# A conv pre-activation kernel: the tail's queue of stores and loads, one behind the other or in turns of seven

**Trace summary.** How to read it: one execution, slowest core, us unless ns; L and a number is a source line. 1 busy time by engine, 2 the same in 40 slices (tenths; PEclk the granted TensorE clock), 3 DMA queues, 4 the chain that set the end, 5 groups by cost and what they waited for, 6 DMA issues and landing times. The chain is left out here.

```text
span 767.4 us, 10202 instructions; the slowest of 8 cores (761.8 to 767.4 us)
## 1 busy us (share of the span) xinstructions
PE 562.1 (73%) x3953; PEld 524.3 (68%) x3953; DVE 575.0 (75%) x731; ACT 474.5 (62%) x499; POOL 304.3 (40%) x251
## 2 busy tenths in 40 slices
PE   6999949999999878688687877787878779600000
PEld 5899848888889877677686877776867778600000
DVE  0000057877777699999999999999999999999741
ACT  0000020000003899999999979999999999896900
POOL 2000000700002765675767566757677676210000
PEclk9999969999999999999999899999999999955555
DMA  7899101444410556787868756868678676999998
GB/s 220 216 281 293 35 0 59 161 164 150 134 46 29 112 134 141 159 162 140 171 139 172 157 120 131 175 137 176 141 158 172 138 141 107 206 274 328 323 329 319
DMA packets 46528, 127.61 MB, mean 166 GB/s; under 512 B 5232, under 2 KB 21648, under 8 KB 44432
## 3 DMA queue, kind: packets, MB, share of 16 engines
q0 software_dynamic: 12960, 47.19, 34.0%
q1 hardware_dynamic: 33520, 79.77, 32.7%
HBM read 48.31 MB, written 46.14 MB: 123 GB/s over the span
## 5 line engine op out<-in xcount | busy, mean ns | idle before, releaser
L556 PE MATMUL region<-band,t 128*128 128x128 f32 x2504 | 316.0, 283 | 82.7 <-POOL t L403 25.5
L556 PEld LDWEIGHTS region<-band,t 128*128 128x128 f32 x2504 | 298.6, 197 | 96.0 <-issue 42.5
L688 ACT ACTIVATE logs<-region 128x1024 f32<-128x1024 f32 x64 | 62.4, 1031 | 118.3 <-PE region L571 113.3
L523 PE MATMUL region<-logs 128*128 128x256 f32 x512 | 110.9, 379 | 0.0
L523 PEld LDWEIGHTS region<-logs 128*128 128x128 f32 x512 | 97.1, 190 | 13.1
L467 PE MATMUL region<-big 128*128 128x257 f32 x256 | 79.5, 392 | 7.2 <-DMA big<-in_xw 7.2
L415 POOL TENSOR_TENSOR logs<-logs 128x1024 f32<-128x1024 f32 x32 | 65.2, 2038 | 23.0 <-DVE logs L1223 22.8
L688 ACT ACTIVATE region<-region 128x1024 f32<-128x1024 f32 x64 | 66.0, 1031 | 12.2 <-PE region L556 12.2
L1101 DVE TENSOR_TENSOR logs<-logs 128x1024 f32<-128x1024 f32 x32 | 51.9, 1623 | 14.3 <-ACT logs L735 14.3
L1011 DVE CUSTOM_DVE_ANT_0 big<-region,logs 128x512 f32<-128x512 f32 x61 | 42.1, 690 | 22.3 <-PE region L523 22.3
L421 POOL DMA_DIRECT2D logs<-logs x31 | 27.4, 883 | 78.6 <-ACT logs L700 78.6
(11 more groups left out here) (194 smaller groups left out, 1062.4 us busy)
## 6 DMA issues: line engine op xcount, KB each, us to landing
logs<-logs POOLq DMA_DIRECT2D x62, 512.0 KB, 4.7
out<-big SPq DMA_DIRECT2D x60, 512.0 KB, 8.5
logs<-in_xc SPq DMA_DIRECT2D x16, 1024.0 KB, 4.8
big<-in_xw SPq DMA_DIRECT2D x15, 1024.0 KB, 14.2
out<-logs POOLq DMA_DIRECT2D x28, 512.0 KB, 8.5
t<-out SPq DMA_DIRECT2D x20, 512.0 KB, 15.7
logs<-out SPq DMA_DIRECT2D x8, 512.0 KB, 16.4
big<-in_xw SPq DMA_DIRECT2D x2, 256.0 KB, 3.0
```

What stands on the lines that cost most here:

```text
L523: ins = t.matmul(by_row[:, :, r, :], xt[:, n % XT_RING, at + r, jh, :], weights[:, jh, :], start=(jh == 0), stop=(jh == 1))
L556: ins = t.matmul(dst[:, j * W:(j + 1) * W], part, band[:, k, :], start=(part is parts[0]), stop=(part is parts[-1]))
L688: a.activation(dst[:, :], src[:, :], ACT.Ln, bias=EPS, scale=scale).then_inc(logged[k], 1)
```

**Timings so far.**

| what | value |
| --- | --- |
| median of 3 runs | 769.35 us (765.86 to 792.65) |
| the profiled execution | 769.37 us, span 767.4 us on its slowest core |
| busy: PE / VectorE / ScalarE / GpSimd | 562.1 / 575.0 / 474.5 / 304.3 us |
| gate's argument ready (L1135) | 670.05 us |
| store of unit 0 issued (L285) | 673.82 us |
| last load issued (L273) | 734.66 us |
| last add (L1193) | 752.12 us, 1.22 us long |
| last four stores issued from (L298) | 753.75 us |
| stores `out<-big`, median from issue to landing in 680 to 767.4 us | 14.4 us |
| loads `t<-out` / `logs<-out`, the same | 17.9 / 17.4 us |

**Reference program.**

```python
x = x + _L0_conv_ref(_gn(x), L0_conv_gamma)     # channel attention: softmax(v^T v), residual
x = x + _L1_conv_ref(_gn(x), ...)

def _L1_conv_ref(x, ...):
    x = (x - xmin) / (xmax - xmin + EPS)
    measures = jnp.stack([_box_sum(x, k) for k in (2, 4, 8, 16)], axis=-1)
    log_m = jnp.log(measures + EPS)
    alphas = ...                                 # slope of log_m over the log of the scale
    squeeze = alphas.mean(axis=(1, 2))           # over all pixels
    excite = jax.nn.sigmoid(jax.nn.relu(squeeze @ w1 + b1) @ w2 + b2)
    sim = (a * b).sum(-1) / (norm(a) * norm(b) + EPS)
    x = x * excite[:, None, None, :]
    return sim * jax.nn.sigmoid(alpha_norm) + (1.0 - sim) * x
```

**Patch.** The queue's order of work in the tail is changed; the engines' instructions and the bytes are the same. Units 0 to 27 are taken in four groups of seven. Of a group, seven stores are issued, each behind its add. Then the queue waits until the first five of them have landed and issues the seven loads of the next group. Before the next group's stores it waits until the first five of those loads have landed. The loads of units 0 to 6 stand where they stood. The stores of a group count on two semaphores, five on one and two on the other.

```diff
-            for u in range(LATE):
-                sp.wait_ge(added, u + 1)
-                sp.dma_start(out_unit[u // CHUNKS, u % CHUNKS], slot[:, u, :]).then_inc(out_stored, 16)
-
-                if u == 0:
-                    sp.wait_ge(curve_ready, UNITS)
-                    load_back(5)
-                if u == 2:
-                    sp.wait_ge(rest_summed[0], 16 * CHUNKS)
-                    load_back(6)
-                if u + len(back) < LATE:
-                    load_back(u + len(back))
+
+            burst = len(back)
+            for first_of in range(0, LATE, burst):
+                if first_of:
+                    sp.wait_ge(loaded[burst - 3], 16 * (first_of // burst + 1))
+                for u in range(first_of, first_of + burst):
+                    sp.wait_ge(added, u + 1)
+                    sp.dma_start(out_unit[u // CHUNKS, u % CHUNKS], slot[:, u, :]
+                                 ).then_inc(out_stored if u - first_of < burst - 2 else rest_stored, 16)
+
+                    if u == 0:
+                        sp.wait_ge(curve_ready, UNITS)
+                        load_back(5)
+                    if u == 2:
+                        sp.wait_ge(rest_summed[0], 16 * CHUNKS)
+                        load_back(6)
+                if first_of + burst < LATE:
+                    sp.wait_ge(out_stored, 16 * (burst - 2) * (first_of // burst + 1))
+                    for u in range(first_of + burst, first_of + 2 * burst):
+                        load_back(u)
             for k in range(UNITS - LATE):
...
-            sp.wait_ge(out_stored, 16 * LATE)
+            sp.wait_ge(out_stored, 16 * (burst - 2) * (LATE // burst))
+            sp.wait_ge(rest_stored, 16 * 2 * (LATE // burst))
             sp.wait_ge(late_stored, 16 * (UNITS - LATE))
```

More of the change, by code:

```diff
@@ L176, in mk_conv_preact @@
         gated_by_act, added = sem("gated_by_act"), sem("added")
-        out_stored = sem("out_stored")
+        out_stored, rest_stored = sem("out_stored"), sem("rest_stored")
         pool_own = sem("pool_own")
```

**Effect.** Slower: a run takes 1.2% more time than it did.

With the change the kernel takes 776.56 us (median, 774.72 to 777.66) against 768.1 us before in the same comparison: ratio 1.0119, 95% interval 1.0099 to 1.0139, a loss of 8.5 us by the medians and of about 9 us by the ratio. One of the four runs before, and one of a later experiment, ran in a slower state of the chip (792.65 and 812.13 us); the ratios compare the other runs. The profiled execution took 777.66 us with a span of 775.6 us on core 7.

What follows compares the result with a forecast made beforehand. DMA engines bound the tail: store 13 at 717.5 us, then 48 us of transfers, about 2 us of start and 2 us for turns end the span near 770 us, median 772 us; 8 times in 10 between 763 and 782.

Steps and rivals of the forecast that it cites:

- a stall of 5 us at the first refill: At add 7, load 7 waits for store 6: VectorE stalls about 5 us, add 13 moves from 711.01 to about 716 us.
- the tail is bound by the DMA engines: In the tail, the DMA share is full at 316 to 326 GB/s with loads and stores mixed; VectorE waits for loads.
- a short queue's landing time: At load 7, a 512 KB load on a short queue lands in about 3.6 us, about 5 us behind a store.
- the payback by a better rate: From 717.5 us, sorted transfers take 1.46 us, not 1.61 us mixed, paying back most of the lost lookahead, not all.
- 33 transfers of 512 KB at 1.46 us: From 717.5 us, 14 loads and about 19 stores remain: 48 us, if loads alone run at the stores' rate.
- The turn term: After 717.5 us, 2 us for turns that the two transfers left in flight do not cover.
- The rival in which turns cost 3 to 4 us each and the rate stays mixed: In the tail, neighbouring cores take other turns, keeping the rate mixed: about 780 us; no chance of its own given.

**Why the prediction had the direction right and the size wrong.**

The main cause of the loss: the tail lives on full DMA engines, and the change issues the next seven loads only when VectorE has used up every sum in SBUF, so that the DMA engines run short of work at the turns, and the kernel takes 776.56 in place of 768.1 us. From the gate's argument to the end, in the mean of the cores, the engines were busy for about as long as before, but idle for 11.0 us in place of 3.6 us. In every variant that was run the length of this stretch and the idle time differ from before by the same amount, to within 0.7 us. (One profiled execution of each; busy time is the DMA share times the length. A turn is the point where the queue goes from one group's stores to the next group's loads; the two waits on landings are those for five landed stores and for five landed loads that the change puts there.)

| mean of 8 cores, gate's argument to end | us | DMA share | DMA engines busy, us | idle, us |
| --- | --- | --- | --- | --- |
| before | 97.8 | 0.964 | 94.2 | 3.6 |
| the change | 104.7 | 0.895 | 93.7 | 11.0 |
| the change without both waits on landings | 104.3 | 0.901 | 94.0 | 10.3 |
| the change without the wait for landed loads | 104.4 | 0.896 | 93.6 | 10.8 |
| the change with its first turn undone | 99.7 | 0.940 | 93.7 | 6.0 |
| turns of four, no waits on landings | 98.3 | 0.965 | 94.9 | 3.4 |
| the kernel before with the first turn alone | 102.0 | 0.924 | 94.2 | 7.8 |

With only the first of the three turns undone the kernel took 770.44 us; with only that turn added to the kernel before, 771.69 against 767.01 us. With both waits on landings taken out and the order kept it took 776.12 us, so the waits are not the cause.

The prediction said 772 us, 2.65 us above the median it had, by a stall of 5 us at the first refill, most of which a better rate would pay back. Point by point:

- That the tail is bound by the DMA engines, and that the first refill would stall VectorE, was right. The stall was sized at 5 us and measured 5.4 to 7.9 us by core; the add of unit 13 moved by 6.7 us in the mean, where 5 were forecast. The estimate had a short queue's landing time, 3.6 us and about 5 us behind a store; with seven loads issued together the first needed 6.1 to 7.3 us from its issue to its use on the slowest core.
- The step that failed is the payback by a better rate. From the add of unit 13 to the end the prediction allowed 54 us (716 to 770): 33 transfers of 512 KB at 1.46 us, as if loads alone ran at the rate of stores alone, 4 us for start and turns, and the add itself. Measured, the mean of the cores is 57.0 us, and it was 56.8 us before: no payback. The count was right, 17.39 MB or 33.2 transfers. By the DMA share the engines were busy for 51.8 us of this, 1.56 us for each transfer; before, the same working gives 1.57 us. So sorting into turns brought no rate, and 33 x 0.10 = 3.3 us of the forecast were not there.
- Stores, nearly alone, did run as assumed or better: on the slowest core 390 GB/s or 1.34 us each for 8 us, and 363 GB/s or 1.44 us over 16 us near the end. Loads, nearly alone, did not: at the second and third turn, whose 14 loads the sum counted, 328 GB/s in the mean of the cores (from 5 us behind the issue of a turn's first load to the next store), or 1.60 us each. That is about the rate of loads and stores mixed before, 316 to 326 GB/s.
- The turn term took two transfers left in flight to cover all but 2 us. From 5 us ahead of a group's last add to the next group's first, the DMA engines were idle for 3.7, 2.9 and 1.3 us at the three turns (mean of the cores), so the last two came to about 4 us.
- The rival in which turns cost 3 to 4 us each and the rate stays mixed, for 780 us, came nearer, in the time and in what the traces show. Its reason for the rate, neighbouring cores in different turns, was not tested.
- No term was set for the spread of the cores. Over eight runs of the kernel before, taken beside the variants, and the four of the change, the mean span of the cores rose by 7.0 us (763.0 to 770.0), and the slowest core stood 4.4 us behind that mean in place of 2.5 us.

Why the first turn costs most: until the add of unit 13, VectorE's other work paces the adds, and before the change the DMA engines used that time to load ahead at 304 to 324 GB/s. With the first turn alone added to the kernel before, they had 0.58 of a full share for 10 us at that point, at 158 GB/s, and of the 6.7 us at the add of unit 13 4.2 us were left at the end. Counted from the gate's argument, the later turns push the first add of their group out by another 5 to 7 us too, but within the group the seven sums come close together and most of it is taken back; undoing the first turn leaves only 2.9 us of the loss, with the second and third turn's waits of 5 to 10 us still standing.

Open: turns of four kept the DMA engines full and still took 770.66 against 767.51 us. Over all runs the mean span of the cores is then 765.8 against 763.0 us, while the slowest core stands no farther behind it (2.7 against 2.5 us). The profiled execution, the fastest of its four at 768.83 us, has only 0.6 us of this between gate and end, so its trace does not say where the rest goes. Why the rate of loads alone differs so much from core to core is open as well.

**What to carry to other kernels.**

Where a queue of loads and stores is the bound, ask of a reordering first how many transfers are issued and unlanded at its worst moment, since a refill issued when the last buffer is used costs its whole way from issue to first use (6.1 to 7.3 us here), and time that the DMA engines stand empty early was got back only in part (2.5 of 6.7 us with the first turn alone). A wait of a compute engine for loads is not the measure of this: without waits on landings VectorE waited 21.6 us for loads in turns of four and 25.6 us in turns of seven, but the DMA engines were idle for 3.4 and 10.3 us, and the kernel in turns of four was 5.5 us faster. The rate of stores alone (360 to 390 GB/s here) did not hold for loads alone (328 GB/s in the mean of the cores); take the rate of a direction from a stretch of that direction, and on more than one core.

**What the runs showed of the hardware that was not expected.**

- A full DMA share does not mean a full rate: 694 to 704 us, nearly only loads, showed a share of 0.98 at 256 GB/s, and 732 to 740 us, mostly stores, a share of 1.02 at 390 GB/s, both on core 7 of the changed kernel.
- Loads alone had no one rate. At the first turn of the changed kernel cores 2 to 7 moved 253 to 288 GB/s from 5 us behind the issue of the first load to the next store, cores 0 and 1 379 and 349. The first refills of cores 0 and 1 were issued at 689.2 and 693.5 us, each counted from its own start, those of the other neighbours within 0.6 us of each other; that neighbours slow each other's bursts would fit, but no run moved one against the other.
- With the change the cores grow apart. From the gate's argument to the end, cores 0 and 1, 2 and 3, 4 and 5, 6 and 7 took 102.1 and 104.1, 101.9 and 106.3, 106.6 and 102.1, 105.3 and 109.1 us, where before no two of such neighbours were more than 0.9 us apart. The slowest core sets the time, so part of the loss is this spread. The Trainium skill says on its page HBM Reference, under Specifications (TRN2), that the two cores of a pair share the bandwidth of one memory domain. Bursts of loads that meet would fit the spread by that, but no run here had one core of a pair at rest, so this trace doesn't show it.
